# Cross attention scores in halves of 64 rows, and routing, key copies and factors on other engines, in a two-layer transformer kernel

## The edit

- `scores(n, p)`: two calls per tile, each with four products of 64 rows (two heads) by 154 columns. Rows 0 to 63 write to one bank, rows 64 to 127 to the next; the pair is banks 0 and 1, always. `wo` gets bank 2 for itself. `sadd(n, p)` reads both banks in one instruction of 616 columns, two per tile. `seat(h)` says where head h then lies; `pv` picks by it.
- `kv` (copies into KB): from VectorE to ScalarE, same copies.
- Routing: GpSimd multiplies `zx` with both tokens in one instruction of 1024 columns (`rmul`), VectorE sums 2 x 512 in one (`route`). The three small steps for `comb` go to GpSimd.
- All the places in the tables are new.

```diff
-TILE = {"scores": (28, 44, 45, 56), "sadd": (11, 23, 35, 76), "smax": (94,), "sub": (-44,), "softexp": (130,),
-        "den": (145,), "norm": (50,), "ptrans": (236, 242, 264, 295), "pcopy": (227, 241, 288, 293), "pv": (333,),
-        "ohi": (325,), "olo": (323,), "wo": (385,), "xadd": (403,), "store": (880,)}
-LATE = {"xstat": (421,), "rsx": (285,), "zrow": (437,), "route": (490,), "comb": (433,)}
+TILE = {"scores": (28, 70), "sadd": (-14, 54), "smax": (67,), "sub": (55,), "softexp": (124,), "den": (140,),
+        "norm": (115,), "ptrans": (247, 263, 275, 300), "pcopy": (222, 257, 289, 313), "pv": (329,), "ohi": (320,),
+        "olo": (325,), "wo": (381,), "xadd": (419,), "store": (415,)}
+LATE = {"xstat": (438,), "rsx": (436,), "zrow": (598,), "rmul": (608,), "route": (666,), "comb": (710,)}
...
-        score, turned, back = Banks((0, 1, 2)), Banks((3, 4)), Banks((6, 7))
-        pool_a = {"S": score, "PT": turned, "PV": Banks((5,)), "Wo": score}
+        back = Banks((6, 7))
+        pool_a = {"S": Banks((0,)), "PT": Banks((3, 4)), "PV": Banks((5,)), "Wo": Banks((2,))}
...
+        def seat(h):
+
+            return h // 8 * 8 + h // 2 % 2 * 4 + h // 4 % 2 * 2 + h % 2
...
-            def scores(n, g):
+            def scores(n, p):
                 u, t = divmod(n, 4)
-                p = take("S", n, g)
+                s = take("S", n, p)
                 pe.wait_ge(a_q, 4 * u + 4)
-                pe.wait_ge(v_kb, 4 * (kvi(n) + 1))
-                mms(ps[:, p, 0:308], [(QT[:, u % 2, g, 128 * t:128 * t + 128],
-                                       KB[kvi(n) % 2][:, g, :])]).then_inc(pe_s, 1)
+                pe.wait_ge(a_kb, 4 * (kvi(n) + 1))
+                for j in (0, 1):
+                    for r in (0, 1):
+                        k = slice(64 * r, 64 * r + 64)
+                        m = PE.matmul(ps[:, s + r, 154 * j:154 * j + 154],
+                                      QT[k, u % 2, 2 * p + j, 128 * t:128 * t + 128],
+                                      KB[kvi(n) % 2][k, 2 * p + j, 154 * r:154 * r + 154], start=True, stop=True)
+                m.then_inc(pe_s, 1)
...
-            def sadd(n, g):
-                ve.wait_ge(pe_s, 4 * n + g + 1)
+            def sadd(n, p):
+                ve.wait_ge(pe_s, 2 * n + p + 1)
                 ve.wait_ge(pe_pt, 4 * (n - 2))
                 ve.wait_ge(v_init, 3)
...
+                b = bank("S", n, p)
+                V.tensor_tensor(Sb[:, n % 3, 616 * p:616 * p + 616].rearrange("p (r i k) -> p r i k", r=2, i=4),
+                                ps[:, b:b + 2, 0:308].rearrange("p r (i k) -> p r i k", i=4),
+                                dlt[:, batch(n), :].unsqueeze(1).unsqueeze(1).broadcast_to([128, 2, 4, NK]),
+                                ALU.add).then_inc(v_sadd, 1)
...
             def route(n, i):
                 m = n - NT
-                ve.wait_ge(a_zx, m + 1)
-                ve.wait_ge(ld_win, 32)
-                for r in range(2):
-                    ve.wait_ge(v_sc, 2 * m + r)
-                    V.tensor_tensor_reduce(junk[:, :], zx, rt_[:, r, :], 1.0, 0.0, ALU.mult, ALU.add,
-                                           scol[:, r, m:m + 1]).then_inc(v_sc, 1)
...
+                ve.wait_ge(g_rm, m + 1)
+                V.tensor_reduce(scol[:, :, m], prod, X, ALU.add).then_inc(v_sc, 1)
...
+            def kv(i, part):
...
+                for k in range(4):
+                    A.copy(KB[i % 2][32 * k:32 * k + 32, :, NK * k:NK * k + NK],
+                           KT[L][32 * k:32 * k + 32, :, NK * b:NK * b + NK]).then_inc(a_kb, 1)
...
             def zrow(n, i):
                 m = n - NT
                 ac.wait_ge(g_rx, m + 1)
-                ac.wait_ge(v_sc, 2 * m)
+                ac.wait_ge(g_rm, m)
...
+            def rmul(n, i):
+                m = n - NT
+                gp.wait_ge(a_zx, m + 1)
+                gp.wait_ge(ld_win, 32)
+                gp.wait_ge(v_acc, 8 * NB)
+                gp.wait_ge(v_sc, m)
+                G.tensor_tensor(prod, mid(zx, 2), rt_, ALU.mult).then_inc(g_rm, 1)
```

More of the change, by code:

```diff
@@ L328, in build @@
         sTa = sb("sTa", [128, 3 * D])
-        sT, junk, acc = (sTa[:, i * D:i * D + D] for i in (0, 1, 2))
+        sT, acc = sTa[:, 0:D], sTa[:, 2 * D:3 * D]
         hh = sb("hh", [128, 2, D])
         zx = xn[:, 2, :]
+        prod = sTa[:, 0:2 * D].rearrange("p (r d) -> p r d", r=2)
         sx = sb("sx", [128, 6])
@@ L334, in build @@
         kc = sb("kc", [128, 16])
+        eps4 = sb("eps4", [128, 4])
         tau = kc[:, 12:16]
@@ L610, in fadd @@
                 V.tensor_tensor(x, ps[:, bank("wout", u, t), :], x, ALU.add).then_inc(v_xf, 1)
[L612 to L621, removed]
             def wlo(k):
@@ L764, in whi @@
                 A.copy((Wq, Wo)[k // 4][0][:, k % 4, :], spare[:, k % 4, :]).then_inc(a_whi, 1)
+            def kv(i, part):
+                if part:
+                    return
+                L, b = divmod(i, 4)
+                ac.wait_ge(v_init, 1)
+                ac.wait_ge(v_kv, 8 * L + 4)
+                ac.wait_ge(pe_s, 32 * (i - 1))
+                for k in range(4):
+                    A.copy(KB[i % 2][32 * k:32 * k + 32, :, NK * k:NK * k + NK],
+                           KT[L][32 * k:32 * k + 32, :, NK * b:NK * b + NK]).then_inc(a_kb, 1)
             def softexp(n, i):
@@ L795, in scalar_a @@
             A.dma_start(win4, a["win"]).then_inc(ld_win, 16)
-            walk_a(softexp=softexp, pcopy=pcopy, ohi=ohi, zrow=zrow, ln=ln, xhi=xhi, qcopy=qcopy, sT=sT_, relu=relu, whi=whi, whi0=whi0)
+            walk_a(kv=kv, softexp=softexp, pcopy=pcopy, ohi=ohi, zrow=zrow, ln=ln, xhi=xhi, qcopy=qcopy, sT=sT_, relu=relu, whi=whi, whi0=whi0)
         def gpsimd_a():
@@ L836, in comb_ @@
                     q = slice(m - 3, m + 1)
-                    gp.wait_ge(v_comb, m // 4 + 1)
+                    gp.wait_ge(v_vx, m + 1)
+                    gp.wait_ge(g_rx, m + 1)
+                    G.tensor_tensor(comb[:, q], rsx[:, q], rsx[:, q], ALU.mult).then_inc(g_chain, gc.up())
+                    gp.wait_ge(g_chain, gc.n)
+                    G.tensor_tensor(comb[:, q], comb[:, q], mvx[:, q, 1], ALU.mult).then_inc(g_chain, gc.up())
+                    gp.wait_ge(g_chain, gc.n)
+                    G.tensor_tensor(comb[:, q], comb[:, q], eps4[:, :], ALU.add).then_inc(g_chain, gc.up())
+                    gp.wait_ge(g_chain, gc.n)
                     G.tensor_tensor(comb[:, q], comb[:, q], mhalf[:, 0:4], ALU.pow).then_inc(g_chain, gc.up())
@@ L847, in wbias @@
                                       lnwb[:, 4 + i:5 + i].broadcast_to([128, 128])).then_inc(g_cf, 1)
+            G.memset(eps4[:, :], 1e-5).then_inc(g_chain, gc.up())
             G.memset(mhalf[:, :], -0.5).then_inc(g_chain, gc.up())
             gp.wait_ge(g_chain, gc.n)
-            walk_a(sub=sub, norm=norm, rsx=rsx_, comb=comb_, rstd=rstd, bias=bias, wbias=wbias)
+            walk_a(sub=sub, norm=norm, rsx=rsx_, rmul=rmul, comb=comb_, rstd=rstd, bias=bias, wbias=wbias)
         def sync_a():
```

67 lines of the change are left out of this document (28 added, 39 removed).

## The computation

```
x = x + cross_attention_0(layernorm(x), ctx)     # 16 heads of 32, 77 keys, keys scaled by tau, delta added
x = x + ffn(layernorm(x))                        # 512 -> 64 -> 64 small nets of 16 -> 512
x = x + cross_attention_1(layernorm(x), ctx)
light = local_attention(layernorm(x))            # 8 heads of 64, windows of 64 rows
s = x . rt                                       # two routing tokens, q and kv
... 50 steps of soft top-k on s, pick 256 rows for queries and 512 for keys per batch
heavy = attention(x[picked q], x[picked kv])     # 8 heads of 64
x = x + light; rows picked for queries get heavy, the others a constant row
```

## Where the time went without the edit

| | us |
|---|---|
| median of 3 runs | 3246.03 |
| lowest, highest | 3242.84, 3247.76 |
| the profiled execution | 3259.53 |
| its span, first to last instruction | 3257.7 |

### Profiler output for the unedited kernel

One profiled execution on the slowest core, in us unless ns is written; L12 is line 12 of the kernel. 1 busy time (PEld: TensorE's weight loads), 2 busy tenths in 40 slices (PEclk: granted clock), 3 DMA queues, 4 the chain that ended last, 5 costly groups with the idle time before them and its releaser, 6 DMA issues.

```text
span 3257.7 us, 52982 instructions
## 1 busy us (share of the span) xinstructions
PE 3098.0 (95%) x20930; PEld 2422.7 (74%) x20930; DVE 2533.8 (78%) x4502; ACT 1547.0 (47%) x2573; POOL 1630.1 (50%) x1171
## 2 busy tenths in 40 slices
PE   7999999999999999999987999999999999988998
PEld 4777777777777777777765777777777777766786
DVE  4798888888989999999974666677888785566453
ACT  1565666566665555555543433333333333334343
POOL 1655555556565565656641444554455445474200
PEclk9999999999999999999998999999999999998999
DMA  4001010101112110110012111111122221132100
GB/s 157 31 29 53 27 55 27 55 27 59 45 53 77 49 51 37 49 48 37 17 73 71 52 56 52 59 60 62 46 93 82 81 92 56 43 130 63 33 14 14
DMA packets 87447, 180.07 MB, mean 55 GB/s; under 512 B 9526, under 2 KB 10294, under 8 KB 85664
## 3 DMA queue, kind: packets, MB, share of 16 engines
q1 hardware_dynamic: 82512, 161.73, 14.2%
q0 software_dynamic: 3968, 10.50, 1.0%
q10 hardware_dynamic: 720, 4.46, 0.3%
HBM read 106.05 MB, written 70.60 MB: 54 GB/s over the span
## 4 chain that ended last, share of the span: by engine, by line
PE 75%; DVE 17%; issue 4%; POOL 2%; ACT 1%; SPq 1%; DMA 1%; POOLq 0%; DVEq 0%; ACTq 0%
PE ps L264 15%; PE ps L266 14%; PE ps L265 14%; PE ps L259 8%; PE ps L271 6%; PE ps L478 4%; PE ps L1110 3%; PE ps L1130 3%; PE ps L487 2%; DVE mx L640 2%; DVE Sb L634 2%; PE ps L1703 2%; DVE sTa L678 2%; DVE sTa L603 1%; DVE dn L645 1%
## 5 line engine op out<-in xcount | busy, mean ns | idle before, releaser
L824 POOL TENSOR_TENSOR Sb<-Sb,dn 128x1232 f32<-128x1232 f32 x128 | 295.1, 2305 | 276.2 <-DVE dn L648 276.2
L819 POOL TENSOR_TENSOR Sb<-Sb,mx 128x1232 f32<-128x1232 f32 x128 | 289.3, 2260 | 284.5 <-DVE mx L640 282.3
L774 ACT COPY PT<-ps 77x512 f32<-77x512 f32 x512 | 292.8, 579 | 183.1 <-PE ps L478 181.6
L259 PE MATMUL ps<-KB,QT 128*128 128x308 f32 x1024 | 330.2, 431 | 42.9 <-DVE XB L660 26.7
L1517 POOL TENSOR_TENSOR Sw<-Sw,dw 128x1024 f32<-128x1024 f32 x128 | 242.5, 1895 | 232.2 <-DVE dw L1235 231.9
L1462 ACT COPY PU<-ps 128x512 f32<-128x512 f32 x256 | 141.2, 589 | 437.9 <-PE ps L271 436.9
L1512 POOL TENSOR_TENSOR Sw<-Sw,mw 128x1024 f32<-128x1024 f32 x128 | 243.5, 1902 | 121.7 <-DVE mw L1228 121.6
L478 PE MATMUL ps<-ident,Sb 128*77 128x128 f32 x2048 | 295.4, 277 | 1.7 <-POOL Sb L824 1.2
L478 PEld LDWEIGHTS ps<-ident,Sb 128*77 128x77 f32 x2048 | 242.9, 148 | 71.2 <-issue 34.0
L634 DVE TENSOR_TENSOR Sb<-ps,dlt 128x308 f32<-128x308 f32 x512 | 233.1, 464 | 32.5 <-PE ps L259 30.5
L259 PEld LDWEIGHTS ps<-KB,QT 128*128 128x128 f32 x1024 | 169.1, 191 | 103.7 <-DVE XB L660 44.5
(11 more groups left out here) (275 smaller groups left out, 8065.2 us busy)
## 6 DMA issues: line engine op xcount, KB each, us to landing
XB<-in_x SPq DMA_DIRECT2D x16, 1024.0 KB, 5.4
x_scratch<-XB SPq DMA_DIRECT2D x16, 1024.0 KB, 4.3
XB<-x_scratch SPq DMA_DIRECT2D x16, 1024.0 KB, 5.7
x_scratch<-XB SPq DMA_DIRECT2D x64, 256.0 KB, 2.0
XL<-x_scratch SPq DMA_DIRECT2D x64, 256.0 KB, 3.1
XY<-x_scratch SPq DMA_DIRECT2D x64, 256.0 KB, 2.8
y_scratch<-XY SPq DMA_DIRECT2D x64, 256.0 KB, 2.0
out<-yo SPq DMA_DIRECT2D x64, 256.0 KB, 2.0
```

The source lines that it names most:

```text
L259: m = PE.matmul(outp, l, r, start=(i == 0), stop=(i == len(pairs) - 1))
L774: A.copy(PT[:, 4 * g:4 * g + 4, :], ps[0:NK, bank("PT", n, g), :].rearrange("p (c n) -> p c n", c=4)).then_inc(a_pt, 1)
L819: G.tensor_tensor(sv, sv, last(mx[:, n % 2, :], NK), ALU.subtract).then_inc(g_sub, 1)
L824: G.tensor_tensor(sv, sv, last(dn[:, n % 2, :], NK), ALU.mult).then_inc(g_norm, 1)
```

## Timing with the edit

| | before | after |
|---|---|---|
| median, us | 3245.65 | 3139.28 |
| lowest, highest, us | 3242.84, 3247.76 | 3136.0, 3140.98 |
| span of the profiled execution, us | 3257.7 | 3139.1 |

What follows compares the result with a forecast made beforehand. PE was taken to bound layer 0 and VectorE layer 1; 4.5 stretches of sixteen tiles at 10.6 us plus 3.5 at 15.2, minus 4.5, gave 96 us, so the median goes from 3246 to 3150 us, range 3100 to 3200.

Steps and rivals of the forecast that it cites:

- What bounds each layer: Stage A before: PE bounds layer 0 (210.6 of 215 us busy), VectorE layer 1 (184.0 of 189); after, PE both.
- Scores: Stage A on PE: 64-row halves run side by side, 0.82 us per half; 0.54 us gained per tile, 8.6 per sixteen.
- sadd, rmul, route: Stage A instruction prices: 0.79 us per VectorE addition, 2.58 for GpSimd's routing product, 1.21 for VectorE's routing sum.
- Layer 1: Sixteen stage A tiles fall from 189.0 to 174 us, 15.2 gained, with PE the bound and 2 us left idle.
- more than that: Rival, 3110 us, chance 0.18: modelled ends in PE's busy time and its idle time go, 5 us per sixteen tiles.
- Layer 0: Sixteen stage A tiles fall from 215 to 204.4 us, 10.6 gained, with 2 us of PE idle time left.
- Routing: Two VectorE products at 1496 ns become one sum: VectorE loses 28.6 us per sixteen tiles, GpSimd gains 41.3.
- Key copies: Off VectorE, they return about 2 us of PE idle time per sixteen layer 0 tiles; 0.3 us each on ScalarE.
- The end: At the end, GpSimd's routing product and VectorE's sum replace two faster steps: 2.5 us more, once.
- the rival on GpSimd: Rival, 3179 us, chance 0.17: GpSimd binds layer 1, idling 1.5 us per tile, so sixteen tiles take 182 us.
- Halves one after the other: Rival, 3291 us, chance 0.03: score halves don't run side by side; PE needs 9.3 us more per sixteen tiles.
- The pair of banks that binds PE to VectorE: Rival, 3285 us, chance 0.08: PE waits for each score addition, 1.2 us per tile; 39 us slower.

Runs made afterwards that it cites:

- run at place 640: Changed kernel with the routing products back on VectorE as two multiply-and-sum instructions, placed at 640, ahead of the softmax sum and reciprocal: 3162.5 us, ratio 0.9749.
- run at place 666: Changed kernel with the routing products back on VectorE as two multiply-and-sum instructions per layer 1 tile, order kept: 3226.2 us, ratio 0.9949.

## Looking back

### Why the prediction came out right, and where it didn't

- **What bounds each layer: right.** PE in layer 0, VectorE in layer 1, PE in both after. With full-row scores and all the other changes layer 0 gains only 2.1 us (214.9 to 212.8), layer 1 13.1, and PE is the bound there too (175.9 of 175.9). How much of the 13.1 is VectorE's relief, and how much the banks and the order, isn't shown beyond the 7.1 of the routing and the 2.7 of the copies.
- **Scores: mechanism right, size a little high.** Forecast 0.54 us per tile, measured 7.4/16 = 0.46. The half ahead of `pv` gained the 0.32 that was forecast. Too high was the other one: 0.22 forecast, 0.12 to 0.16 measured. The sum counted the change of shape once (0.82 us for a half; 0.72 from its own start and 0.09 in the transposes ahead make 0.81), but what stands behind this half pays 0.06 to 0.1 again.
- **sadd, rmul, route: right.** Forecast 0.79, 2.58 and 1.21 us, measured 0.78, 2.38 and 1.21. VectorE's busy time in layer 1 was put at 144 and is 147, GpSimd's at 158 and is 152.
- **Layer 1: gain too small, 15.2 against 20.5.** The failed term is the 2 us left idle and busy time taken at face value. PE's 180.4 busy us held 4.5 that were only modelled ends ahead of waits: with full rows and no waits it is 175.9. Less 7.4 for the scores gives 168.5, and PE idles not at all. This is the mechanism of the rival "more than that", which held in layer 1 alone.
- **Layer 0: gain too large, 10.6 against 8.0.** Here the failed step is "2 us of idle time left": PE idles 5.7. The sum saw the wait for `sadd` only as a matter of one pair of banks; it priced `accu` at nothing, though it stands ahead of `sadd` and lasts 2.55 us where it meets `sub`. With that removed the layer takes 200.9, 3.5 less than forecast.
- **Routing: right sum, cause half understood.** The 1496 ns were taken as the price of the products. The earlier trace rows showed 642 to 2633 with a median of 693: most of the price was GpSimd's. In the run at place 640 about as many run long, 55 of 128 against 58, but 1.50 us at the median in place of 2.62; against that the move itself is worth 23 us. Of the 47.9 us that the products took of VectorE in sixteen tiles before, 25.8 were waiting (128 x (1496 - 690) ns over four stretches).
- **Key copies: small as said, in another place.** Forecast 2 us per sixteen tiles in layer 0; measured none there, 2.7 in layer 1, and the rest at the start. A copy costs ScalarE 0.45 us, not 0.3. And the 1224 ns that the sum took as VectorE's price were for the most part GpSimd's, as with the products: a copy that meets none of its long instructions takes 0.30 to 0.32 us.
- **The end: 4.6 us, not 2.5.** PE idles from 1708.6 to 1718.85 before, 10.3 us, and 14.9 us after. With GpSimd's product halved it is 12.7. The chain goes through one `prod`: ScalarE's row can't start before GpSimd's product before, and that not before VectorE's sum.

```profile
1602.18 2.34 POOL L839 TENSOR_TENSOR sTa<-xn,KT 128x1024 f32<-128x1024 f32 x1 [0.39 <-DVE scol L676]
1605.92 2.34 POOL L839 TENSOR_TENSOR sTa<-xn,KT 128x1024 f32<-128x1024 f32 x1 [1.40 <-DVE scol L676]
...
1613.84 1.94 PE L271 MATMUL ps<-ident,xn 128*128 128x128 f32 x8 [14.86 <-DVE xn L1204]
```

- **Banks: a row misread.** The 44.5 us of the earlier trace rows are PEld's, whose loads overlap PE's products. PE itself sat idle 26.7 us for that bank, and not at all after. No term of the sum hung on it. (The 693 ns that the rival on GpSimd gives to rows 8 stand in rows 9.)
- **The sum.** 4.5 x 8.0 + 3.5 x 20.5 - 4.6 = 103 us against 96, and the traces show 105 in stage A. Two errors of opposite sign, -12 and +19, made it better than its terms: that it came so near is in part luck. The 4.5 and 3.5 stretches aren't even either: from one key copy to the next the gain is 0.2 us in the first stretch, 8.0 in each of the next three, 16.5 between the layers, 20.5 twice and 21.1 from the last to stage B, with 2.2 ahead of the first. Taken back one by one, scores, routing (at the better place), copies and start cost 49, 23, 15 and 5 us, 92 of the 106; what the wider addition, `comb`, the banks and the rest of the order are worth by themselves isn't shown.
- **Rivals.** GpSimd as the bound: no. Halves one after the other: no, 0.72 us for eight. The pair of banks that binds PE to VectorE: not with the new order (5.7 us idle per sixteen tiles, against the 13 from which it decides), but with the old one PE waits 29 us and the kernel is slower, as that rival's arithmetic had it. It was weighed as if only the pair mattered; the order is what decides it.

### What to carry to other kernels

Before you price an instruction of VectorE by its mean, look at its shortest, median and longest case: three lines of this kernel whose longest was over three times their shortest (products, accumulations, key copies) paid for a neighbour on GpSimd. A cheap repair, worth 21 us here, is to give such an instruction a place where that neighbour can't run yet. And when a buffer is merged into one, as the pair of score banks here, the order of everything around it is part of the edit: the new scores gained some 50 us in one order and lost some 180 in another.

### What the hardware showed that was not expected

**An instruction of VectorE with two operands in SBUF, or a copy, that began inside a long one of GpSimd's ended only after it.** Of the 112 accumulations in the changed kernel, 78 did not begin inside a long GpSimd instruction and took 0.73 to 0.75 us; the 34 that did ended 0.55 us after it, whenever they had begun, and took 0.88 to 2.63. Of the 128 products of the kernel before, 70 took at most 0.70 us and 58, all begun inside `norm` (L824), 2.62 at the median. One such case in the kernel before, GpSimd's row, then VectorE's:

```profile
1272.45 2.70 POOL L824 TENSOR_TENSOR Sb<-Sb,dn 128x1232 f32<-128x1232 f32 x1
...
1273.08 2.62 DVE L678 CUSTOM_DVE_ANT_0 sTa<-xn,KT 128x512 f32<-128x512 f32 x1
```

The product ends 0.55 us after `norm`. Additions that read PSUM (`sadd`, at most 0.80 us) and sums of one operand (`smax`, 1.42 us) take the same time beside GpSimd as alone. The key copies have one operand and were held up all the same: in the kernel before, 22 of the 32 began well inside a long GpSimd instruction and ended 0.17 to 0.18 us after it, the others took 0.30 to 0.32. Line 620 there (ns, min/median/max):

```profile
L620 DVE COPY KB<-KT x32: 299/1282/2258, 46.9 to 1452.7; 32x308 f32<-32x308 f32 x32
```

An instruction of GpSimd on one column did no harm: in the run at place 666, 46 products began inside its power of one column (L834, 1.0 us) and took 0.69.

The Trainium skill, "SBUF — State Buffer", section "SBUF: two separate sides", says of two operands: VectorE with two SBUF inputs and GpSimd share a port pair that is locked for a whole instruction by whoever starts first. The traces agree: VectorE's end comes 0.55 us after GpSimd's, and the other way round `sub`, begun 0.16 us after an accumulation, takes 2.69 us in place of 2.25. The prediction hadn't used it.

**A late copy costs PE twice.** In the run with routing at place 666, PE's granted clock falls after a pause. Two windows of 4 us, one behind the other (columns as above):

```profile
1280.00:1284.00 4.00, 2.12 (x43) 1.50 (x43) 3.97 (x7) 2.10 (x4) 2.53 (x4) 1.00 0.00 0
1284.00:1288.00 4.00, 4.00 (x25) 3.38 (x25) 3.87 (x8) 3.82 (x7) 2.71 (x2) 0.60 0.19 70
```

PE is idle for half of the first; in the second the clock is 0.60 in the mean, so most of it passes at 1.2 GHz in place of 2.4. Over sixteen tiles the mean is 0.96 and PE is busy for 177 us with the work of 168.5: at most about 8 of the 22 us lost are the clock (busy time ahead of a wait has modelled ends), and the rest are waits.
